# Table sums made by accumulating DMAs, all signs turned to sums, and reordered queues in an fp32 Strassen-Winograd kernel

## The edit

The signs of the sums of W's blocks and of the x blocks are moved, so that every T is a sum written in place. T1 and T3 are made by DMAs within SBUF that add to their destination, issued by GpSimd (two halves of 512 KB each); T2 and T4 stay with VectorE. The two copies of the rank columns into `r_sum` in pairs 0 and 1 are dropped, and `split_r` reads the accumulator. The orders of ScalarE, VectorE, GpSimd and TensorE change.

```diff
-        t_ready = sems("t_ready", ["T1", "T2", "T3", "T4"])
+        t_ready = sems("t_ready", ["T2", "T4"])
+        t_landed = {t: [sem(f"{t}_landed{h}") for h in range(2)] for t in ("T1", "T3")}
...
-                op for S1 / S4: ALU.add / ALU.subtract; differ_a: ALU.subtract
+                op for S1 / S4: ALU.subtract / ALU.add; add_a: ALU.add
...
+            def add_t(name, h):                       # GpSimd
+                at, other = {"T1": ("B11", "B12"), "T3": ("B12", "B22")}[name]
+                if name == "T1":
+                    pool.wait_ge(m_biased["B12"], HK * (h + 1))
+                else:
+                    pool.wait_ge(m_landed["B22"][h], 16)
+                    wait_t(pool, "T1", h)
+                pool.wait_ge(table_hi[TABLE_OF[at]], parts_up_to(TABLE_OF[at], h * HK + HK - 1))
+                pool.wait_ge(table_lo[TABLE_OF[at]], parts_up_to(TABLE_OF[at], h * HK + HK - 1))
+                nc.gpsimd.dma_start(m_block(at, h), m_block(other, h), accum_op=ALU.add).then_inc(t_landed[name][h], 16)
...
             gather_b(0, 0)
             gather_b(1, 0)
+            for h in range(2):
+                add_t("T1", h)
             gather_a(1)
             gather_g(1)
+            for h in range(2):
+                add_t("T3", h)
             bias_g(1)
...
 # ScalarE, first pair
-                split_table("P5")
                 split_b(1, 0)
                 copy_z("C11", 0)
                 split_left(6)
                 split_g(1)
-                split_table("P7", (0,))
+                split_table("P5", (0,))
                 copy_z("C21", 0)
                 split_u("C22", 0)
+                split_table("P5", (1,))
                 split_left(7)
-                split_table("P7", (1,))
+                split_table("P7", (0,))
 # ScalarE, second pair
                 copy_z("C12", 0)
+                split_table("P7", (1,))
                 split_table("P6", (0,))
...
-                split_left(8)
                 fill_stack(0, 1)
                 split_r(1, 1)
+                split_left(8)
...
 # VectorE, first pair
                 split_table("B12", 1)
-                make_t("T1", 0)
                 split_table("P3", 0)
-                sum_r(0)
-                split_table("P3", 1)
                 fill_stack(0, 0)
                 split_r(1, 0)
-                make_t("T1", 1)
+                split_table("P3", 1)
...
                 fill_stack(1, 0)
-                make_t("T3", 0)
                 split_u("C12", 0)
                 split_b(1, 0)
                 split_left(5)
-                split_table("P5", 0)
                 split_left(6)
-                make_t("T3", 1)
-                split_table("P5", 1)
+                split_g(1)
+                split_table("P5", 0)
                 split_u("C22", 0)
+                split_table("P5", 1)
+                split_left(7)
                 make_t("T2", 0)
-                split_left(7)
                 make_t("T2", 1)
 # VectorE, second pair
                 split_first_quads(0)
-                split_g(1)
                 split_table("P7", 0)
                 split_table("P7", 1)
                 split_first_quads(1)
-                split_table("P6", 0)
                 split_u("C11", 1)
                 split_r(0, 1)
+                split_table("P6", 0)
                 split_b(0, 1)
                 split_table("P6", 1)
                 fill_stack(0, 1)
-                split_left(8)
-                sum_r(1)
                 split_r(1, 1)
                 split_u("C21", 1)
+                split_left(8)
                 make_t("T4", 0)
...
 # TensorE, second pair
                 plain_product(1, 4)
-                mix_r(1, 1)
                 add_rank("C11", 1)
                 plain_product(1, 5)
+                mix_r(1, 1)
                 mix_u("C21", 1)
```

More of the change, by code:

```diff
@@ L176, in cond_resid_kernel @@
         g_biased, g_hi_ready, g_lo_ready = sem("g_biased"), sem("g_hi_ready"), sem("g_lo_ready")
-        a_differed = sem("a_differed")
+        a_added = sem("a_added")
         quad_hi_ready = [sem(f"quad_hi_ready{i}") for i in range(2)]
@@ L254, in cond_resid_kernel, with wait_t @@
         TABLE_OF = {"B11": "P1", "B21": "P2", "B12": "B12", "B22": "P3"}
+        def wait_t(eng, name, h):
+            if name in t_landed:
+                eng.wait_ge(t_landed[name][h], 16)
+            else:
+                eng.wait_ge(t_ready[name], h + 1)
         def wait_over(eng, name):
@@ L311, in wait_table_source @@
             if p in TABLE_SUM:
-                eng.wait_ge(t_ready[TABLE_SUM[p]], h + 1)
+                wait_t(eng, TABLE_SUM[p], h)
             elif TABLE_SOURCE[p] in m_biased:
@@ L442, in bias_g, with add_a @@
                                         ALU.add).then_inc(g_biased, 1)
-            def differ_a(g):
+            def add_a(g):
                 pool.wait_ge(a_landed, 32 * (g + 1))
                 n = KH * RANK
-                nc.gpsimd.tensor_tensor(a_raw[:, 1, n:2 * n], a_raw[:, 1, n:2 * n], a_raw[:, 1, 0:n], ALU.subtract)\
-                  .then_inc(a_differed, 1)
+                nc.gpsimd.tensor_tensor(a_raw[:, 1, n:2 * n], a_raw[:, 1, n:2 * n], a_raw[:, 1, 0:n], ALU.add)\
+                  .then_inc(a_added, 1)
             def bias_m(name, h):
@@ L458, in make_sum @@
             def make_sum(name, g):
-                one, two, op, to = {"S1": ("A21", "A22", ALU.add, s_sum[:, 0, :]),
+                one, two, op, to = {"S1": ("A21", "A22", ALU.subtract, s_sum[:, 0, :]),
                                     "S2": ("S1", "A11", ALU.subtract, s_sum[:, 1, :]),
                                     "S3": ("A11", "A21", ALU.subtract, x_block("A21")),
-                                    "S4": ("A12", "S2", ALU.subtract, s_sum[:, 1, :])}[name]
+                                    "S4": ("A12", "S2", ALU.add, s_sum[:, 1, :])}[name]
                 ins = []
@@ L481, in make_sum @@
                 nc.gpsimd.tensor_tensor(to, ins[0], ins[1], op).then_inc(sum_ready[name], 1)
+            def add_t(name, h):
+                at, other = {"T1": ("B11", "B12"), "T3": ("B12", "B22")}[name]
+                if name == "T1":
+                    pool.wait_ge(m_biased["B12"], HK * (h + 1))
+                else:
+                    pool.wait_ge(m_landed["B22"][h], 16)
[3 more added lines that the diff above has]
+                nc.gpsimd.dma_start(m_block(at, h), m_block(other, h), accum_op=ALU.add).then_inc(t_landed[name][h], 16)
             nc.gpsimd.memset(ident[:, :], 0.0).then_inc(ident_ready, 1)
@@ L506, in _ @@
             make_sum("S2", 2)
-            differ_a(2)
+            add_a(2)
             bias_g(2)
@@ L519, in _ @@
                     make_sum("S2", g + 1)
-                    differ_a(g + 1)
+                    add_a(g + 1)
                     bias_g(g + 1)
@@ L560, in split_u @@
                     if name == "C21":
-                        act.wait_ge(r_summed, g + 1)
+                        act.wait_ge(r_lo_ready[1], g + 1)
                     source = acc_data(DIRECT_ACCUMULATOR[g][name])
@@ L589, in split_quads @@
                 else:
-                    act.wait_ge(a_differed, turn(g))
+                    act.wait_ge(a_added, turn(g))
                 cols, raw = quads(group, g)
@@ L619, in split_r @@
                     source = acc_rank("c" if g else "b")
-                else:
-                    act.wait_ge(r_summed, g + 1)
-                    source = r_sum[:, 1, :]
+                elif g >= D:
+                    act.wait_ge(r_summed, turn(g))
+                    source = r_sum[:, 1, :]
+                else:
+                    act.wait_ge(first_done, block_done(g, "C21"))
+                    source = acc_rank(DIRECT_ACCUMULATOR[g]["C21"])
                 if g + s:
@@ L781, in make_t @@
             def make_t(name, h):
[L782 to L792, removed]
-                else:
-                    dve.wait_ge(t_ready["T2"], h + 1)
+                at, other = {"T2": ("B22", "B11"), "T4": ("B21", "B22")}[name]
+                if name == "T2":
+                    wait_t(dve, "T1", h)
+                    wait_t(dve, "T3", h)
+                else:
+                    dve.wait_ge(m_biased["B21"], HK * (h + 1))
+                    wait_t(dve, "T2", h)
                 dve.wait_ge(table_hi[TABLE_OF[at]], parts_up_to(TABLE_OF[at], h * HK + HK - 1))
                 dve.wait_ge(table_lo[TABLE_OF[at]], parts_up_to(TABLE_OF[at], h * HK + HK - 1))
-                nc.vector.tensor_tensor(m_block(at, h), m_block(one, h), m_block(two, h), ALU.subtract).then_inc(t_ready[name], 1)
+                nc.vector.tensor_tensor(m_block(at, h), m_block(at, h), m_block(other, h), ALU.add).then_inc(t_ready[name], 1)
             def split_table(p, h):
@@ L824, in sum_chain @@
                 ready = {"U2": u2_ready, "U3": u3_ready}.get(name) or c_summed[name]
```

(25 more changed lines are left out.)

## The program it belongs to

```python
# x: (128, 128, 1024) fp32; subjects in 0..7, adapters in 0..6, one of each per sample
w = weights[subjects]                                   # 8 matrices of 128 x 128
x = x + jnp.einsum('bct,bcd->bdt', x, w)
H = jnp.einsum('btd,od->bto', x, W)                     # W: 1024 x 1024
xa = jnp.einsum('btd,brd->btr', x, A[adapter])          # rank 16
delta = jnp.einsum('btr,bor->bto', xa, Bm[adapter])
return x + H + delta * scalings[adapter][:, None, None]
```

## Baseline

| | before |
|---|---|
| median of 3 runs | 228.0 us (227.65 to 228.31) |
| profiled execution, its own time | 228.04 us |
| its span, slowest core | 224.7 us (all cores 222.5 to 224.7) |
| granted TensorE clock | 0.996 to 1.0 |
| TensorE matmul busy | 214.0 us, 95% |
| VectorE busy | 157.8 us, 70% |
| ScalarE busy | 113.2 us, 50% |
| GpSimd busy | 107.9 us, 48% |
| mean DMA rate | 141 GB/s |

### Profiler output for the unedited kernel

How to read it: one execution, slowest core, us unless ns; L and a number is a source line. 1 busy time by engine, 2 the same in 40 slices (tenths; PEclk the granted TensorE clock), 3 DMA queues, 4 the chain that set the end, 5 groups by cost and what they waited for, 6 DMA issues and landing times.

```text
span 224.7 us, 4659 instructions; the slowest of 8 cores (222.5 to 224.7 us)
## 1 busy us (share of the span) xinstructions
PE 214.0 (95%) x1622; PEld 204.3 (91%) x1622; DVE 157.8 (70%) x248; ACT 113.2 (50%) x214; POOL 107.9 (48%) x100
## 2 busy tenths in 40 slices
PE   7689989999999999999999999999999998999994
PEld 7489989998999999999899999999899997999993
DVE  2467999998997178774789439754778539762672
ACT  4456649663556164462564544452654544460632
POOL 3548862258928517570945464571846354310000
PEclk9999999999999999999999999999999999999998
DMA  6999814464102870379106830479106850342113
GB/s 135 290 310 329 308 38 142 133 241 86 58 24 57 236 250 1 63 216 284 50 3 207 220 151 35 106 200 256 50 1 215 175 221 3 85 148 96 47 47 140
DMA packets 14581, 31.77 MB, mean 141 GB/s; under 512 B 2144, under 2 KB 2400, under 8 KB 14560
## 3 DMA queue, kind: packets, MB, share of 16 engines
q1 hardware_dynamic: 11088, 20.98, 29.1%
q0 software_dynamic: 3328, 10.50, 17.6%
q10 hardware_dynamic: 144, 0.02, 0.1%
HBM read 23.09 MB, written 8.39 MB: 140 GB/s over the span
## 4 chain that ended last, share of the span: by engine, by line
PE 84%; DMA 5%; issue 4%; DVE 2%; ACT 2%; POOL 1%; DVEq 0%; ACTq 0%
PE acc_a L1082 24%; PE acc_c L1082 22%; PE acc_b L1082 21%; PE z_ps L1212 9%; DMA a_raw<-a_rows,rows 3%; PE z_ps L1238 3%; ACT b_now L611 2%; PE acc_b L1061 1%; DMA ids<-tokens 1%; PE acc_a L1196 1%; DVE chain L825 1%; DVE m_lo L805 1%; PE acc_c L1091 1%; POOL a_raw L410 1%; PE acc_c L1196 1%
## 5 line engine op out<-in xcount | busy, mean ns | idle before, releaser
L1082 PE MATMUL acc_a<-m_lo,left_hi 128*128 128x256 f32 x176 | 35.3, 282 | 0.0
L860 DVE SCALAR_TENSOR_TENSOR b_now<-b_raw,b_now 64x1024 fp32r<-64x1024 f32 x16 | 23.9, 1496 | 10.6 <-ACT b_now L611 10.2
L1082 PE MATMUL acc_c<-m_lo,left_hi 128*128 128x256 f32 x144 | 28.8, 281 | 0.0
L1082 PE MATMUL acc_c<-m_quad,left_hi 128*128 128x256 f32 (+1 forms) x136 | 27.9, 286 | 0.0
L1082 PE MATMUL acc_c<-m_quad,left_lo 128*128 128x256 f32 (+1 forms) x136 | 27.7, 285 | 0.0
L611 ACT ACTIVATE b_now<-b_raw 128x1024 fp32r<-128x1024 f32 x16 | 18.4, 1155 | 18.3 <-PE z_ps L1238 18.3
L1082 PE MATMUL acc_b<-m_lo,left_hi 128*128 128x256 f32 x136 | 27.2, 282 | 0.0
L1082 PEld LDWEIGHTS acc_a<-m_lo,left_hi 128*128 128x128 f32 x176 | 27.1, 189 | 0.0
L410 POOL DMA_INDIRECT a_raw<-a_rows,rows x16 | 19.6, 1223 | 14.9 <-DVE m_quad L844 8.7
L777 DVE TENSOR_TENSOR left_lo<-x_in,left_hi 128x512 fp32r<-128x512 f32 x32 | 23.9, 761 | 2.9 <-ACT left_hi L532 1.9
L410 POOL DMA_INDIRECT g_raw<-w,rows x16 | 19.6, 1224 | 11.3 <-DVE g_now L853 6.8
(11 more groups left out here) (132 smaller groups left out, 519.2 us busy)
## 6 DMA issues: line engine op xcount, KB each, us to landing
x_in<-x SPq DMA_DIRECT2D x32, 256.0 KB
out<-z_out SPq DMA_DIRECT2D x27, 256.0 KB, 2.4
m_raw<-wt SPq DMA_DIRECT2D x8, 256.0 KB, 7.8
m_raw<-wt SPq DMA_DIRECT2D x4, 512.0 KB, 9.7
out<-s_sum SPq DMA_DIRECT2D x4, 256.0 KB, 4.3
a_raw<-a_rows,rows POOLq DMA_INDIRECT x16
g_raw<-w,rows POOLq DMA_INDIRECT x16
b_raw<-b_rows,rows POOLq DMA_INDIRECT x16
```

The costliest lines, as they stand in the source:

```text
L860: nc.vector.scalar_tensor_tensor(low, b_raw[P // 2:P, s, 0:O], b_raw[P // 2:P, s, O:O + 1], low, ALU.mult, ALU.subtract)\
L1082: done = mm(cols, part[:, n % LEFT_RING, k, :], rhs, start=starts and k == 0 and part is left_hi and side is hi, stop=k == KH - 1 and part ...
```

## Measured

New time over old: 1.0101, so slower.

The changed kernel is slower: its time is 1.0101 of the time before, 95% interval 1.0064 to 1.0138, which on 228.0 us is about 230.3 us.

The account below looks back on a forecast made before the run. TensorE was taken to bound the kernel almost everywhere. 228.0 us less 0.9 and 0.6 gave 226.5; 0.3 us for late DMA landings made 226.8 us, range 225.9 to 230.0 us.

Parts of the forecast that it names:

- Both removed waits: Pairs 0 and 1: TensorE's waits for `mix_u("C11", 0)`, 0.9 us, and the r rest at 50.66 us, 0.6 us, vanish.
- VectorE's relief: VectorE loses four sums of 1.22 us and two copies of about 0.2 us, pairs 0 and 1; no gain counted.
- The gather behind T1: Pair 1's `a_raw` gather queues behind T1's 1 MB; landings after about 32.5 us push back the stack: 0.3 us likeliest.
- the first wait: TensorE's wait for `mix_u("C11", 0)`, which needs the stack VectorE filled from 28.06 to 28.67 us: 0.9 us should vanish.
- The strongest way to the other side: Adding DMAs well under half plain rate: T1 lands near 38 us, TensorE waits 3-4 us, about 230 us; slower 0.28.

## Afterwards

### Why the prediction was wrong

**The cause.** The kernel became slower because two adding DMAs of 512 KB were put ahead of the gather of `a_raw` on GpSimd's DMA queue. ScalarE could split `a_raw` only 5 to 7 us later; it and VectorE, which both work in order, did not get to the stack of pair 0 before that, and TensorE stood still for 2.1 to 5.3 us before the 128 x 128 product of block C21. With that one gather moved ahead of the two DMAs, and nothing else, the kernel took 0.9944 of the time before instead of 1.0101, 3.6 us less on 228.0.

**Both removed waits: right.** The prediction took 0.9 us and 0.6 us off for two waits of TensorE behind work that VectorE no longer does first. Both vanished. With T1 and T3 made by VectorE again and the new orders kept, the kernel took 0.9895 of the time before, 2.4 us less, more than the 1.5 us of the sum (the interval is 1.6 to 3.2 us less). The 1.5 us were read on one core; over all eight the two waits together were 1.5 to 2.2 us. Whether that is the whole reason is not shown.

**VectorE's relief: right to count it as nothing.** That same run has the four sums, about 5 us, back on VectorE and is the fastest of those that compute everything. With all four adding DMAs cut to nearly nothing, VectorE relieved and the DMA engines too, the kernel took 0.9872 of the time before, no clear difference from 0.9895.

**The gather behind T1: right mechanism, its size missed.** The prediction saw that the gather of `a_raw` would queue behind T1 and hold ScalarE back from the stack, but took its cost as nearly nothing. This is the step that failed: "I take 0.3 us for that in the likeliest case". It measured 2.1 to 5.3 us. The prediction let landings up to about 32.5 us be free; `a_raw` was split at 34.3 to 37.0 us. Three things were left out of that estimate. T1's 1 MB was costed from its own start, but it was issued behind the two gathers of `b_raw` and moved at 209 to 225 GB/s from 30 to 36 us with the DMA engines full, so its second half landed at 36.5 us on the core looked at, with `a_raw` just as late. And TensorE wants the stack earlier once the first wait is gone: on core 3 it was there at 33.7 us rather than 35.9 us, and 1.3 us of that is the removed wait. The gain of the change used up part of the slack that the estimate counted on. Third, VectorE's own job on `a_raw` stands ahead of its part of the stack and took 0.90 to 1.52 us, 0.35 us where GpSimd's addition to `g_raw` did not overlap it. With the gather moved ahead it took 0.35 or 0.36 us again.

**The clock: missed altogether.** No term stood for it. On the core that waited 5.3 us the granted clock was 0.50 until about 45 us, and the next 6.18 us of matmuls would have taken 3.60 us at full clock: 2.6 us more. Cores of that execution that waited 2.1 to 2.5 us kept a mean of 0.996 or more. That is no safe length, though: with T1's DMAs cut to 32 bytes a partition, waits of 1.8 and 2.7 us near 52 us were each followed by a stretch at half clock that cost 1.5 us, and with T1 as plain copies waits of 2.5 and 2.9 us were too, at a cost of about 1.5 and 2.8 us. Of the 72 core spans behind the ratio of the changed kernel, the 20 with a mean clock under 0.987 have a median of 228.1 us, and the 18 with 0.994 or more 223.7 us. With the gather moved ahead, none of 56 is under 0.994.

**The strongest way to the other side: its time right, its condition not.** The prediction named this very stall at about 230 us, but tied it to adding at well under half the plain rate. With T1 made by plain copies of the same bytes `a_raw` was still split at 31.8 to 35.5 us and three of eight cores waited 1.6 to 2.9 us; the ratio was 0.9987. Bytes ahead in the queue were enough for part of the stall, and adding did the rest. That its 230 us met the measured 230.3 us is partly luck: it counted 3 to 4 us of waiting in all, also for tables made from T3, where the waits for the stack were 2.1 to 5.3 us, no table held TensorE up between 20 and 72 us, and the half clock came on top.

**A second cost not foreseen.** With T1's DMAs cut to nearly nothing the kernel still took 1.0015 of the time before: on two of eight cores a store of pair 0 landed late, ScalarE waited 1.8 and 2.7 us for its buffer, and TensorE as long for the next stack, with 1.5 us of half clock behind. With T3's DMAs cut as well the kernel took 0.9872, and the wait was gone. In the changed kernel only one core waited there, 1.0 us, and it was the one with the shortest first stall, 2.1 us; that the first stall gives the stores time is argued from that. With the gather moved ahead and all bytes kept, no core waited there. What remains open is whether the adding DMAs bring anything over VectorE once the gather is placed well: 0.9944 and 0.9895 have intervals that overlap.

### What to carry to other kernels

Before work is moved from an engine to a DMA, ask whether that engine's work is what TensorE waits for; if an order alone removes the wait, take the order. A large transfer put into a queue can delay the landing of what is issued behind it, so list what stands there, find the in-order engines that take those data, and look at the job after the one that waits. Read the slack on all cores, in the time that the change itself will leave, and count with a long stall of TensorE what a halved clock may cost behind it: here 2.6 us after 5.3 us, and after waits of 1.8 to 2.9 us anything from nothing to 2.8 us.

### What the runs showed of the hardware

On core 3 adding DMAs within SBUF took 5.1 to 10.5 us from issue to landing for 512 KB (median 6.9 us), the gathers and another half among them; the software queue's bytes rose by 2.09 MB for four halves of 512 KB, so the profile counts an added byte once. While T1 was added, from 30 to 36 us on core 3, the DMA share was 0.91 to 1.05 at only 209 to 225 GB/s; before, 267 GB/s went with a share of 0.81 from 20 to 30 us (core 6). The Trainium skill ("DMA: Bandwidth & Descriptors", Issuing engines are not separate DMA queues) says that DMAs of all engines run on the same 16 DMA engines and interleave; the traces agree: with T1 cut and T3 whole, plain stores issued by SyncE took a median of 9.0 us to land beside T3 and x loads 11.1 us on core 2, and with T3 cut as well 6.4 and 8.1 us.

VectorE's 128x192 split of `a_raw` for pair 1 took 0.34 to 0.42 us on the 40 cores, over all seven profiles, where GpSimd's 128x256 addition to `g_raw` overlapped it by less than 0.2 us, and 0.90 to 1.52 us on the 16 where it overlapped by 0.67 us or more. No run was made to separate the two.
